# Cross attention: weighing the values in two bundles of four key blocks per unit instead of four bundles of two

### What does this kernel compute?

```python
# q: (2, 512, 256), kv: (2, 1024, 128); 16 heads of 64
qh = (q @ Wq).reshape(B, N, 16, 64).transpose(0, 2, 1, 3)
kh = (kv @ Wk).reshape(B, M, 16, 64).transpose(0, 2, 1, 3)
vh = (kv @ Wv).reshape(B, M, 16, 64).transpose(0, 2, 1, 3)
scores = jnp.einsum('bhnd,bhmd->bhnm', qh, kh) * 64 ** -0.5
attn = jax.nn.softmax(scores, axis=-1)
out = jnp.einsum('bhnm,bhmd->bhnd', attn, vh)
return out.transpose(0, 2, 1, 3).reshape(B, N, 1024) @ Wo + bo
```

### Which lines change?

TensorE's queue weighs blocks 0 to 3 at the end of a unit, ahead of the last k projection, and blocks 4 to 7 in the middle of the next unit, ahead of its sum of exponentials; before, pairs of blocks were weighed at four places. One `shift` and the first `next_max` change places. ScalarE copies the weighed output (`copy_o`) later to match. VectorE's and GpSimd's orders are untouched.

```diff
--- before.py
+++ after.py
@@ -801,13 +801,12 @@
                         exp_x(unit, kb)
                     if more:
                         high_k(unit + 1, nb, 1)
-                    if earlier:
-                        copy_o(unit - 1)
                     for kb in (2, 3):
                         exp_x(unit, kb)
                     if more:
                         copy_v(unit + 1, nb, 0)
                     if earlier:
+                        copy_o(unit - 1)
                         copy_sum(unit - 1, nb)
                     for kb in (4, 5):
                         exp_x(unit, kb)
@@ -1570,14 +1569,12 @@
                         pe.wait_ge(mx_ok, max_count(0, 7))
                     score(unit, b, 1)
                     shift(unit, 0)
+                    if more:
+                        next_max(unit + 1, nb, 0)
                     shift(unit, 1)
                     if more:
-                        next_max(unit + 1, nb, 0)
                         pe.wait_ge(k_out, k_count(unit + 1, 0))
                         k_job(pair1, nb, 1)
-                    if earlier:
-                        weigh_x(unit - 1, nb, 6)
-                        weigh_x(unit - 1, nb, 7)
 
 
                     if more:
@@ -1589,9 +1586,9 @@
                         next_max(unit + 1, nb, 2)
                         pe.wait_ge(k_out, k_count(unit + 1, 1))
                         v_job(pair1, nb, 0)
-                    weigh_x(unit, b, 0)
-                    weigh_x(unit, b, 1)
                     if earlier:
+                        for kb in range(4, KB):
+                            weigh_x(unit - 1, nb, kb)
                         if more:
                             pe.wait_ge(v_out, v_count(unit + 1, 0))
                         else:
@@ -1611,8 +1608,6 @@
                         else:
                             pe.wait_ge(v_out, v_count(unit + 1, 0))
                         v_job(pair1, nb, 1)
-                    weigh_x(unit, b, 2)
-                    weigh_x(unit, b, 3)
 
 
                     if more:
@@ -1625,10 +1620,10 @@
                     if not last:
                         pe.wait_ge(v_out, v_count(unit + 1, 1))
                         q_job(unit + 2, p + 1, b)
-                    weigh_x(unit, b, 4)
-                    weigh_x(unit, b, 5)
                     if more:
                         next_max(unit + 1, nb, 7)
+                    for kb in range(4):
+                        weigh_x(unit, b, kb)
                     if not last:
                         pe.wait_ge(q_out, unit + 3)
                         k_job(p + 1, b, 0)
@@ -1673,7 +1668,7 @@
             with pe.Fori(1, PAIRS - 1) as p:
                 pe_pair(p)
             pe_pair(PAIRS - 1, last=True)
-            for kb in (6, 7):
+            for kb in range(4, KB):
                 weigh_x(UNITS_X - 1, 1, kb)
             pe.wait_ge(wo_ok, PAIRS)
 
```

### What does the profiler show before the change?

The page is one execution under the profiler, slowest core; times in us unless marked ns, Lnnn a source line. Parts: engine busy times, 40 slices in busy tenths (PEclk is TensorE's granted clock), DMA queues, the critical chain, the costliest instruction groups (busy, mean ns, idle before and its releaser), DMA issues. The chain is left out here.

```text
span 937.8 us, 15647 instructions
## 1 busy us (share of the span) xinstructions
PE 855.5 (91%) x5244; PEld 570.1 (61%) x5244; DVE 553.7 (59%) x911; ACT 382.7 (41%) x592; POOL 514.1 (55%) x427
## 2 busy tenths in 40 slices
PE   3398987899999999999999989788999999999997
PEld 3255555555555555555555545766777777777775
DVE  5458678455665665555665663477555555555554
ACT  2366663444454445444444445442222222222222
POOL 2245454667777787777777777722334334334330
PEclk9789997999999999999999999999999999999999
DMA  4000000000000000000000000201111111111101
GB/s 158 0 2 1 0 0 23 1 18 0 2 17 0 17 0 17 0 17 0 0 0 0 0 1 1 70 35 34 36 48 50 34 50 50 34 50 50 34 34 45
DMA packets 10922, 21.79 MB, mean 23 GB/s; under 512 B 2480, under 2 KB 5296, under 8 KB 10672
## 3 DMA queue, kind: packets, MB, share of 16 engines
q1 hardware_dynamic: 10896, 21.45, 7.1%
HBM read 20.40 MB, written 1.05 MB: 23 GB/s over the span
## 5 line engine op out<-in xcount | busy, mean ns | idle before, releaser
L544 POOL TENSOR_TENSOR acc<-acc,pT 128x1024 f32<-128x1024 f32 x96 | 228.6, 2382 | 29.6 <-ACT pT L781 19.9
L1148 DVE TENSOR_REDUCE nmx<-banks 128x1 f32<-128x512 f32 x256 | 164.5, 686 | 134.8 <-PE banks L1503 134.7
L781 ACT ACTIVATE pT<-banks 128x1024 f32<-128x1024 f32 x128 | 124.8, 1025 | 94.4 <-PE banks L1540 89.1
L608 POOL CAST wf_h<-wf_raw 128x512 fp32r<-128x512 f32 x64 | 44.5, 695 | 180.0 <-PE banks L1787 119.3
L1551 PE MATMUL banks<-pT,v_f 128*64 128x512 f32 x512 | 123.8, 605 | 0.0
L1825 PE MATMUL banks<-nT_h,wf_h 128*128 128x512 f32 x272 | 118.8, 437 | 1.7 <-DVE hid L1284 1.7
L1827 PE MATMUL banks<-nT_h,wf_l 128*128 128x512 f32 x272 | 107.5, 395 | 0.0
L1826 PE MATMUL banks<-nT_l,wf_h 128*128 128x512 f32 x272 | 106.5, 391 | 0.0
L1289 DVE TENSOR_TENSOR hid_l<-hid,hid_h 128x512 fp32r<-128x512 f32 x68 | 67.2, 988 | 47.5 <-ACT hid_h L901 47.5
L901 ACT ACTIVATE hid_h<-hid 128x512 fp32r<-128x512 f32 x68 | 43.0, 632 | 123.6 <-DVE hid L1287 111.8
L1278 DVE TENSOR_TENSOR gc<-banks,sg 128x512 f32<-128x512 f32 x64 | 44.3, 692 | 68.9 <-ACT sg L897 66.6
(11 more groups left out here) (239 smaller groups left out, 1752.4 us busy)
## 6 DMA issues: line engine op xcount, KB each, us to landing
wf_raw<-wf_dram SPq DMA_DIRECT2D x34, 384.0 KB, 3.0
wraw<-wx_dram SPq DMA_DIRECT2D x8, 384.0 KB, 3.0
x_sb<-x_dram SPq DMA_DIRECT2D x2, 512.0 KB, 4.2
ctxT<-ctxT_dram SPq DMA_DIRECT2D x1, 1024.0 KB, 7.1
out_dram<-y_out SPq DMA_DIRECT2D x4, 256.0 KB, 2.5
sel<-sel_dram SPq DMA_DIRECT2D x1, 768.0 KB, 6.1
wqkv<-wqkv_dram SPq DMA_DIRECT2D x1, 384.0 KB, 6.4
wp<-wp_dram SPq DMA_DIRECT2D x1, 256.0 KB, 6.6
```

Source lines behind the costliest of these rows:

```text
L544: pool.tensor_tensor(dst, left, this, ALU.add).then_inc(add_ok, 1)
L781: act.activation(pT[:, kb].rearrange("p h t -> p (h t)"), banks[:, r:r + 2].rearrange("p h t -> p (h t)"), ACT.Exp).then_inc(ex_ok, 1)
L1148: dve.tensor_reduce(nmx[:, s // QB, h, s % QB:s % QB + 1], banks[:, bank + h], AX.X, ALU.max, negate=True)\
```

### How long did it take before?

| what | value |
|---|---|
| median of three runs | 941.85 us |
| profiled execution, its own time | 939.88 us |
| span of its instructions | 937.8 us |
| granted TensorE clock, mean (share of full speed) | 0.975 |
| PE matmul busy | 855.5 us (91%) |
| VectorE busy | 553.7 us (59%) |
| GpSimd busy | 514.1 us (55%) |
| ScalarE busy | 382.7 us (41%) |

### What was expected?

TensorE's nearly full queue was taken to bound the 26.4 us cross-attention units. Exposed waits of 1.2 and 1.6 us less a 1.0 us gain add 1.8 us per unit, 27 us over fifteen, on 941.85: 969 us, between 952 and 982.

### What happened to the run time?

The kernel now needs 1.9% more time.

The kernel with two bundles took 960.62 us (957.72 to 962.54, four runs), the kernel before 942.89 us on the same chip: a ratio of 1.0188, 95% interval 1.0143 to 1.0232. It is 17.7 us slower; the forecast was 969 us, between 952 and 982.

What follows compares the result with a forecast made beforehand.

Steps and rivals of the forecast that it cites:

- the wait before the transpose would go: End of each cross-attention unit: 3.8 us of TensorE work covers VectorE's 1.29 us last maximum, removing a 0.82 us wait.
- The gain of 1.0 us per unit: Per cross-attention unit: the 0.82 us transpose wait goes and fewer tile-shape changes save 0.2 us, together 1.0 us.
- the forecast's estimate for two changes of tile shape fewer: TensorE's queue in each cross-attention unit: two bundles fewer save a few changes of tile shape, estimated at 0.2 us.
- The first gap: Start of a unit, before the third maximum's product: 1.9 us of cover taken away leaves 1.2 us of waiting.
- The second gap: Second half, fifth to seventh maximum: VectorE's chain takes 5.6 us, TensorE's work falls from 5.9 to 4.0, exposing 1.6 us.
- no other gap becomes short: Rest of the cross-attention unit: beyond the unit's start and the chain with three reciprocals, no gap becomes short.
- two of four gaps lose theirs: TensorE's order in a cross-attention unit: two of the four gaps lose their bundle of weighings.
- The sum, 1.8 us for fifteen units, 27 us: Fifteen units that prepare a successor: 1.2 + 1.6 - 1.0 = 1.8 us more each, 27 us on 941.85.
- it would end faster if VectorE got ahead of both gaps (927 us): Neither gap is exposed, only the 1.0 us gain per unit remains: 927 us; chance of faster by over 0.5%: 0.12.

### Why was the prediction right, and where its sizes were off?

**The cause.** The kernel became slower (942.89 to 960.62 us) because TensorE's weighings had covered VectorE's work between the row maxima, and moving them into two long bundles laid it bare in two places. A product is TensorE's pair of matmuls for one of a unit's eight row maxima; each waits until VectorE has reduced the one before. The larger is a chain of a maximum, three reciprocals and a maximum ahead of the seventh product. With TensorE's new order kept and only the three reciprocals of VectorE spread out, one ahead of each of three maxima, the kernel took 940.56 us: 20.1 us less, more than the whole loss of 17.7. The wait of 1.26 us in each inner unit before the seventh product was gone, and these units take 26.2 to 26.5 us instead of 27.7 to 27.9. The other place is the start of a unit: the first maximum, and the low part of k with the second maximum behind it. With the weighing of blocks 4 and 5 put back there alone, the kernel took 946.87 us, 13.7 us less. The two together (33.8 us) exceed the loss because the change also brings a gain of about 1.1 us per unit.

**That the wait before the transpose would go: right.** The wait of 0.7 to 0.9 us before the transpose of the maxima is gone in every unit that the change touches. But the reason was incomplete, and that the cover was enough was in part luck. The forecast had 1.29 us of maximum to cover. In one unit of the kernel after, the eighth maximum begins only 1.3 us after its product was issued (357.88 against 356.54 us), behind the low part of q, and VectorE's join of the eight maxima behind it took 1.35 us; over all units the join took 0.97 us in the median, up to 1.49, against 0.17 us in the median before. From the eighth product to the end of the join it is 4.0 us in that unit; TensorE's work beside it, 3.65 us of weighing and the k projection, takes 4.8 us. With half of the weighing at the end (three bundles) 0.55 us of the wait was back, and the kernel took 953.86 us.

**The gain of 1.0 us per unit: right in size.** The exposed waits are 0.36, 0.72 and 1.42 us per unit, 2.5 us together, if each is taken as how much later the product starts than it does in units in which it waits for nothing. The unit grew by 1.4 us, so 1.1 us were gained. By the same measure 0.9 us of it is the wait before the transpose; the other 0.2 us fits the forecast's estimate for two changes of tile shape fewer, at 0.1 us each (see the last section).

**The first gap, forecast to expose 1.2 us at the start of a unit: 1.1 us, in two waits.** The forecast had one wait, ahead of the third product, behind ScalarE's exponentials and the split of k. That one is 0.72 us: VectorE's second maximum cannot begin before the low part of k, and that waits for ScalarE behind two exponentials. Another 0.36 us stands ahead of the second product, which waits for the first maximum, as the bundle between these two products has gone.

**The second gap, forecast to expose 1.6 us behind the three reciprocals: 1.4 us.** The step that was mis-sized is the chain's length: measured from the fifth product to the seventh it was put at 5.6 us (418.63 to 424.16 us, the end of the sixth maximum, is 5.53), and it took 5.4 us (349.09 to 354.52). The sixth maximum ran right behind the reciprocals in both kernels.

**That no other gap becomes short: right but for one unit.** The gap between the seventh and the eighth product lost its bundle too, which the forecast left out when it said that two of four gaps lose theirs. The q projection alone still covers the seventh maximum. In the fifteenth unit there is no q projection, and there the eighth product waited 1.41 us.

**The sum, 1.8 us for fifteen units, 27 us: 17.6 us.** This is the step that was too large. An inner unit grew by 1.4 us instead of 1.8. The step also counted fifteen equal units, but the first has no unit before it to weigh and now weighs four blocks instead of six: it went from 27.1 to 25.0 us, 2.1 us shorter. The fifteenth grew by 0.9 us only, as the wait that it lost before its transpose was 2.78 us. The thirteen between them grew by 18.8 us together; 18.8 + 0.9 - 2.1 is 17.6 us.

**That it would end faster if VectorE got ahead of both gaps (927 us): did not happen.** VectorE's order is fixed by the program, and TensorE ran into its chains in both places. That such a time can be had another way was shown: with the eighth product issued ahead of the last pair of weighings and the join as a reduction of one operand, the kernel with four bundles took 928.36 us.

### What carries over to other kernels?

Work that one engine does between two exchanges with another is cover: before bundling it, list each gap with the other engine's chain in it, and leave in each gap as much as the chain is long; here 0.3 us of slack stood behind a chain of 5.5 us in a kernel whose TensorE was 91% busy. Where the cover has to go, break up the chain instead, by spreading the fixed work of the waiting engine over several gaps (20.1 us here without touching TensorE). A short instruction on such a chain deserves a look at what runs beside it: here a join of 0.17 us took 1.11 us next to a GpSimd addition.

### What did the runs show of the hardware that was not expected?

A VectorE `tensor_tensor` of 128x8 numbers, both operands in SBUF, took 1.11 us while GpSimd ran an addition of 128x1024, and ended 0.03 us after it (348.96 and 348.93 us); with nothing of GpSimd's beside it, it took 0.17 us. Beside the end of a GpSimd cast of 128x256 it took 0.27 to 0.31 us, in five units of the kernel before. Written as a `tensor_reduce` of one operand it took 0.171 to 0.173 us in all sixteen units, fifteen of them in the middle of such an addition, and the kernel fell from 941.65 to 928.36 us. The Trainium skill, "SBUF — State Buffer", section "Who interferes with whom", says that a VectorE instruction with two SBUF inputs contends with a GpSimd instruction that reads SBUF, and that a `tensor_reduce` never does on trn2. The traces agree with both. They also show that the hold is as long as what is left of the addition: where the join fell well inside one, in any of the kernels with the two-operand join, it ended 0.03 us after it, and the longest took 2.15 us, in the kernel with the reciprocals spread.

TensorE pays a little for each change of tile shape: within a run of score products the next pair starts 0.23 us after the last, and after a change of shape 0.33 us (in the kernel before 424.27 to 424.50 us, and 424.50 to 424.83 us to the first matmul of the q projection). The Trainium skill, "TensorEngine Tiling (Array Packing)", section "Key Properties", says that changing the tiling mode drains TensorE; the trace agrees, with 0.1 us here. Two bundles fewer could therefore save only some 0.2 us of a 26.4 us unit.
